# Channel stage of a two-layer metaformer: the sum with y nine tiles ahead, the gate product at the end of TensorE's step, and the indirect loads two a tile

### What does this kernel compute?

```python
# y below is the output of layer 0's scan; t are tokens (image, place, channel)
x = x + y                                        # "x2", the sum that the kernel makes in the channel stage
x = x + blur(_ln_c(x))                           # "x3"; blur: 4x4 taps over the 64x64 places, a channel at a time
t = _to_tokens(x)
n = _ln_t(t)
logits = einsum('bsd,ed->bse', n, gate_w) + gate_b
probs = softmax(logits, axis=1)                  # over the 4096 places
vals, idx = top_k(probs.transpose(0, 2, 1), 8)   # for each image and expert
gathered = take_along_axis(n, idx)               # the chosen tokens
pooled = einsum('bked,bke->bed', gathered, vals) # goes to the experts in the next stage
```

### What does the change do?

Six things move. GpSimd adds y at distance 9 instead of 7, and the pipeline starts 9 steps ahead instead of 7. The loads of x are issued for tile c+11 instead of c+9, and those of y six steps sooner. TensorE's gate product stands at the end of its step, for tiles c-4 and c-3 in even steps, instead of at the start for tiles c-6 and c-5. VectorE's logits come in odd steps, one step sooner for each tile, and all that follows from them once a pair (the parts of the top, the places, the masks, the weights) one step sooner too. The eight indirect loads are issued two a step, in steps 7 to 10, instead of eight in step 8; their use is in step 11 instead of 12. The loop of SyncE is entered in the same way, but fewer of its rounds are in the loop and more stand unrolled behind it.

```diff
--- before.py
+++ after.py
@@ -364,14 +364,14 @@
 
 
 
-        LOGITS_AT = {(2 * q + 6) % PT: q for q in range(IMG_TILES)}
+        LOGITS_AT = {(2 * q + 5) % PT: q for q in range(IMG_TILES)}
         QUARTER = T // 4
-        PART_TOP_AT = {9: 0, 13: 1, 1: 2, 5: 3}
-        MASK_AT = {9: 0, 10: 1, 11: 2, 12: 3}
-        TOP_AT, EXP_AT, PLACE_AT, MARK_AT, GATHER_AT, CHOSEN_AT, SUM_AT, POOLED_AT, STORE_AT = 5, 6, 6, 8, 8, 12, 13, 14, 14
+        PART_TOP_AT = {8: 0, 12: 1, 0: 2, 4: 3}
+        MASK_AT = {8: 0, 9: 1, 10: 2, 11: 3}
+        TOP_AT, EXP_AT, PLACE_AT, MARK_AT, GATHER_AT, CHOSEN_AT, SUM_AT, POOLED_AT, STORE_AT = 4, 5, 5, 7, (7, 8, 9, 10), 11, 12, 13, 13
 
         def pipeline_c(eng, step):
-            pipeline(eng, step, 2 * PT, PT, 7, PT)
+            pipeline(eng, step, 2 * PT, PT, 9, PT)
 
         def wait_c(eng, s, r, c, **kw):
             wait(eng, s, r, c, unroll=2 * PT, **kw)
@@ -384,7 +384,7 @@
         def coming_pair(r, c):
 
             m = c % PT
-            pair = 2 * r + c // PT - (1 if m < 6 else 0)
+            pair = 2 * r + c // PT - (1 if m < 5 else 0)
             return (pair if not isinstance(r, int) or 0 <= pair < PAIRS else None), m
 
 
@@ -982,18 +982,22 @@
                     for img in range(2):
                         sp.dma_start(rows_c[img * E:(img + 1) * E, k, :], root_dram[k, img, :].partition_broadcast(E))\
                           .then_inc(rows_c_loaded[k], 16)
-                if has(9) and c >= -1:
-
-                    if not isinstance(r, int) or c >= 7:
-                        wait_c(sp, gated, r, c - 7)
+                if has(11) and c >= -3:
+
+                    if not isinstance(r, int) or c >= 5:
+                        wait_c(sp, gated, r, c - 5)
                         sp.sem_inc(passed, 1)
-                    load(r, c + 9)
-                if has(PT - c % PT) and c % PT < IMG_TILES and c >= 0:
-
-                    if not isinstance(r, int) or c >= PT:
-                        wait_c(sp, x2_ready, r, c // PT * PT - 1)
+                    if not isinstance(r, int) or c >= -3:
+                        wait_c(sp, x2_ready, r, c + 3)
                         sp.sem_inc(passed, 1)
-                    load_y(r, c // PT + 1, c % PT)
+                    load(r, c + 11)
+                d = c + 6
+                if has(PT - d % PT + 6) and d % PT < IMG_TILES and d >= 0:
+
+                    if not isinstance(r, int) or d >= PT:
+                        wait_c(sp, x2_ready, r, d // PT * PT - 1)
+                        sp.sem_inc(passed, 1)
+                    load_y(r, d // PT + 1, d % PT)
                 pair, m = pair_of(r, c)
                 if pair is not None and m == STORE_AT:
                     sp.wait_ge(masked, 4 * pair + 8)
@@ -1002,7 +1006,7 @@
                            else prob_dram[bass.ds(pair, 1), :, :].rearrange("a p n -> p (a n)"))
                     sp.dma_start(dst, prob[:]).then_inc(prob_stored, 16)
 
-            pipeline(sp, step, 2 * PT, PT, 9, PT)
+            pipeline(sp, step, 2 * PT, PT, 38, PT)
             for k in range(4):
                 sp.wait_ge(x3_stored[k], 16 * (TILES // 4))
             sp.wait_ge(prob_stored, 16 * PAIRS + 16)
@@ -1024,14 +1028,6 @@
 
             def step(r, c, has):
                 pair, m = pair_of(r, c)
-                if has(-6) and c % 2 == 0:
-
-                    n = c - 6
-                    wait(pe, logits_ready, r, n // 2 - 1, unroll=PT)
-                    for img in range(2):
-                        wait_c(pe, x3_ready, r, n + img)
-                        pe.matmul(p_gates[img * E:(img + 1) * E, :], gates_c[:], x_ring[:, (n + img) % PT, :],
-                                  start=True, stop=True).then_inc(gated, 1)
                 if has(-2):
                     n = c - 2
                     wait_c(pe, x3_ready, r, n)
@@ -1062,6 +1058,14 @@
                                        band_cols[:, lo - s * P + P:hi - s * P + P],
                                        start=(s == reach[0]), stop=(s == reach[-1]), skip_group_check=True)
                     mm.then_inc(blurred, 1)
+                if has(-4) and c % 2 == 0:
+
+                    n = c - 4
+                    wait(pe, logits_ready, r, n // 2 - 1, unroll=PT)
+                    for img in range(2):
+                        wait_c(pe, x3_ready, r, n + img)
+                        pe.matmul(p_gates[img * E:(img + 1) * E, :], gates_c[:], x_ring[:, (n + img) % PT, :],
+                                  start=True, stop=True).then_inc(gated, 1)
                 if pair is not None and m == SUM_AT + 1:
 
                     pe.wait_ge(weight_ready, pair + 1)
@@ -1171,9 +1175,9 @@
                         wait_c(pool, minus_ready, r, c + 5)
                         pool.tensor_tensor(shift_c[:, c % 4, :], minus_c[:, k, :], root[:, c % 4, 0:SUB], ALU.mult)\
                             .then_inc(shift_c_ready, 1)
-                if has(7):
-
-                    n = c + 7
+                if has(9):
+
+                    n = c + 9
                     if n % PT < 2:
                         b = 2 * (n // PT) + n % 2
                         alone(pool, y_loaded[b % 4], 16 * IMG_TILES * (r + b // 4 + 1))
@@ -1183,14 +1187,16 @@
                     y_rows = y_ring[:, n // PT % 2 * 2 + n % 2, :].rearrange("p (s r) -> p r s", r=IMG_H)[:, rows, :]
                     pool.tensor_tensor(x_rows, x_rows, y_rows, ALU.add).then_inc(x2_ready, 1)
                 pair, m = pair_of(r, c)
-                if pair is not None and m == GATHER_AT:
-
-                    alone(pool, row_ready, pair + 1)
-                    for k in range(4):
-                        alone(pool, token_stored[k], 16 * 4 * (pair + 1))
-                    if not isinstance(pair, int) or pair:
-                        alone(pool, pool_turned, 2 * pair + 1)
-                    for k in range(8):
+                if pair is not None and m in GATHER_AT:
+                    part = GATHER_AT.index(m)
+
+                    if part == 0:
+                        alone(pool, row_ready, pair + 1)
+                        for k in range(4):
+                            alone(pool, token_stored[k], 16 * 4 * (pair + 1))
+                        if not isinstance(pair, int) or pair:
+                            alone(pool, pool_turned, 2 * pair + 1)
+                    for k in range(2 * part, 2 * part + 2):
                         pool.indirect_dma_start(
                             out=chosen_rows[:, k, :], out_offset=None, in_=token_dram[(c // PT - 1) % 2][:, :],
                             in_offset=bass.IndirectOffsetOnAxis(ap=row[:, k:k + 1], axis=0)).then_inc(rows_landed, 16)
@@ -1301,13 +1307,13 @@
                 if coming is not None and m in PART_TOP_AT:
                     k = PART_TOP_AT[m]
                     alone(dve, logits_ready, 8 * coming + 2 * k + 2)
-                    dve.max(part_top[:, k, :], logits[:, (c - 6) // PT % 2, k * QUARTER:(k + 1) * QUARTER])\
+                    dve.max(part_top[:, k, :], logits[:, (c - 5) // PT % 2, k * QUARTER:(k + 1) * QUARTER])\
                        .then_inc(part_top_ready, 1)
                 if not late and has(0):
                     add_blur()
-                if has(-6) and c % 2 == 0:
-
-                    n = c - 6
+                if has(-5) and c % 2 == 1:
+
+                    n = c - 5
                     q = LOGITS_AT[c % PT]
                     if q == 0:
                         if not isinstance(coming, int) or coming:
@@ -1315,7 +1321,7 @@
                     wait_c(dve, gated, r, n + 1)
                     wait(dve, rows_c_loaded[n // 2 % 2], r, n // 4, per=32, unroll=PT // 2)
                     dve.sem_inc(passed, 1)
-                    dve.tensor_tensor(logits[:, (c - 6) // PT % 2, q * TOK:(q + 1) * TOK], p_gates, rows_c[:, n // 2 % 2, :],
+                    dve.tensor_tensor(logits[:, (c - 5) // PT % 2, q * TOK:(q + 1) * TOK], p_gates, rows_c[:, n // 2 % 2, :],
                                       ALU.mult).then_inc(logits_ready, 1)
                 pair, m = pair_of(r, c)
                 if pair is not None:
```

### Where does the old version spend its time?

How to read it: one execution, slowest core, us unless ns; L and a number is a source line. 1 busy time by engine, 2 the same in 40 slices (tenths; PEclk the granted TensorE clock), 3 DMA queues, 4 the chain that set the end, 5 groups by cost and what they waited for, 6 DMA issues and landing times. The chain is left out here.

```text
span 5122.6 us, 77282 instructions
## 1 busy us (share of the span) xinstructions
PE 4349.1 (85%) x15969; PEld 2402.9 (47%) x15969; DVE 4026.2 (79%) x12736; ACT 1733.7 (34%) x3883; POOL 2081.0 (41%) x2516
## 2 busy tenths in 40 slices
PE   8999999999999999999988856777777777844777
PEld 4444444444444444444433325555565555622333
DVE  8999999999999999999986755877878787841444
ACT  2222222222222222222216744555555555620000
POOL 3333333333333333333320006777777777730000
PEclk9999999999999999999998977889898998967666
DMA  2333333333333333333339996878777787759999
GB/s 75 110 103 100 108 95 109 93 109 92 111 93 108 107 96 111 92 107 95 109 92 373 394 397 223 254 224 250 232 242 244 234 251 223 249 177 353 367 413 383
DMA packets 497497, 973.40 MB, mean 190 GB/s; under 512 B 111216, under 2 KB 113712, under 8 KB 484848
## 3 DMA queue, kind: packets, MB, share of 16 engines
q1 hardware_dynamic: 492528, 960.58, 57.6%
q0 software_dynamic: 4608, 9.58, 0.8%
HBM read 530.62 MB, written 439.35 MB: 189 GB/s over the span
## 5 line engine op out<-in xcount | busy, mean ns | idle before, releaser
L546 PE MATMUL psum<-basis,herm 128*128 128x512 f32 x4608 | 2146.5, 593 | 0.0
L546 PEld LDWEIGHTS psum<-basis,herm 128*128 128x128 f32 x4608 | 820.6, 191 | 737.0 <-issue 671.4
L702 DVE SCALAR_TENSOR_TENSOR basis<-z,basis 128x512 f32<-128x512 f32 x1792 | 1127.6, 676 | 0.0
L597 ACT ACTIVATE z<-psum 128x512 f32<-128x512 f32 x256 | 152.8, 597 | 1938.0 <-PE psum L532 1938.0
L625 POOL TENSOR_TENSOR rstd<-var_eps,minus_half 128x4 f32<-128x4 f32 x512 | 680.3, 1329 | 40.2
L623 POOL TENSOR_TENSOR var_eps<-moments,eps_t 128x4 f32<-128x4 f32 x256 | 141.0, 551 | 1339.7 <-DVE moments L680 908.6
L1060 PE MATMUL psum<-band,blur_in 128*128 128x320 f32 (+4 forms) x2944 | 656.2, 376 | 0.0
L1060 PEld LDWEIGHTS psum<-band,blur_in 128*128 128x128 f32 x2944 | 535.1, 207 | 111.2 <-issue 21.2
L1103 ACT ACTIVATE blur_in<-blur_in,shift_c,root 128x128 f32<-128x128 f32 x1024 | 421.3, 482 | 393.3 <-POOL shift_c L1172 393.2
L675 DVE BATCH_NORM_STATS2 sub_stats<-psum 128x6 f32<-128x128 f32 x2048 | 451.6, 281 | 2.9 <-PE psum L563 1.7
L1168 POOL TENSOR_TENSOR root<-var_sum,half 128x8 f32<-128x8 f32 (+1 forms) x263 | 424.4, 1614 | 1.7 <-POOL minus_c L1162 0.6
(11 more groups left out here) (140 smaller groups left out, 5295.9 us busy)
## 6 DMA issues: line engine op xcount, KB each, us to landing
chunk<-wx_dram SPq DMA_DIRECT2D x40, 2048.0 KB, 19.7
token_dram<-tokens SPq DMA_DIRECT2D x256, 260.0 KB, 5.3
x_in<-in_x_dram SPq DMA_DIRECT2D x256, 256.0 KB, 3.0
x_dram<-x SPq DMA_DIRECT2D x256, 256.0 KB, 2.0
rstd_rows<-rstd_dram SPq DMA_DIRECT2D x256, 256.0 KB, 3.5
wx_dram<-wx SPq DMA_DIRECT2D x32, 2048.0 KB, 6.6
y_dram<-chunk SPq DMA_DIRECT2D x32, 2048.0 KB, 18.8
x_ring<-x_dram SPq DMA_DIRECT2D x256, 256.0 KB, 4.5
```

The lines of the kernel that those rows point to most:

```text
L546: mm = pe.matmul(p_conv[c % 2][:], herm[:, k, :], basis[:, c % 2, k, :], start=(k == 0), stop=(k == DEG))
L702: dve.scalar_tensor_tensor(basis[:, k, d, :], z2[:, k, :], float(CENTRE[d]), basis[:, k, d - 2, :], ALU.subtract, ALU.mult).then_inc(basis ...
```

### How fast was the old version?

| | before |
|---|---|
| median of 3 runs | 5118.37 us (5114.72 to 5118.91) |
| the profiled execution, its own time | 5124.5 us |
| its span in the trace | 5122.6 us |
| mean granted clock of TensorE | 0.917 |
| busy in the span: TensorE, VectorE, ScalarE, GpSimd | 4349.1, 4026.2, 1733.7, 2081.0 us |
| busy from 3100 to 3400 us (channel stage): TensorE, VectorE, ScalarE, GpSimd | 235.76, 226.81, 177.59, 237.72 us |
| the same from 3700 to 4000 us | 230.94, 236.38, 172.72, 230.83 us |

### What happened to the run time?

The kernel now needs 2.7% more time.

| | before | after |
|---|---|---|
| median | 5118.64 us (5114.72 to 5119.36, 4 runs) | 5251.3 us (5248.11 to 5257.32, 4 runs) |
| ratio to before, 95% interval | | 1.0268 [1.0255, 1.0281] |
| span of the profiled execution | 5122.6 us | 5245.9 us |
| mean granted clock of TensorE | 0.917 | 0.910 |
| busy in the span: TensorE, VectorE, ScalarE, GpSimd | 4349.1, 4026.2, 1733.7, 2081.0 us | 4421.3, 4030.0, 1744.5, 2100.4 us |

The change makes the kernel 133 us slower. VectorE's own work did not grow (4026.2 and 4030.0 us); it waits longer. TensorE ran the same instructions 72 us longer, at a lower granted clock.

What follows compares the result with a forecast made beforehand. The prediction took VectorE to set the channel stage's pace. 16 pairs times (4 - 2 - 0.5) = 24 us saved gave 5094 us, range 5040 to 5145 us.

Steps and rivals of the forecast that it cites:

- VectorE sets the pace, by its waits: Channel stage: VectorE sets the pace; its instructions leave no gaps except named waits, which name what stands behind them.
- Fewer waits behind GpSimd's indirect loads, 4 us a pair: VectorE before the blur's addition and channel moments: two thirds of 76.4 us, 6.1 us a pair, go; 4 us a pair saved.
- The row's round trip, 2 us a pair more: VectorE before the logits: the row's 10 us store and load starts two tiles ahead, not three; 2 us a pair more.
- GpSimd's loads ending one tile before their use, 0.5 us a pair: GpSimd's indirect loads in the channel stage now end one tile before their use; costs 0.5 us a pair.
- The y loads give nothing by themselves: The y loads leave the crowded tiles of the channel stage; no gain by themselves.
- The way to the other side: Channel stage: kernel ends slower, chance 0.25; at worst 80 us more, 5198 us; with half of that, 5155 us.
- The rival: Row's trip binds each light tile, five a pair at about 1.3 us; a third of gather's wait freed; slower 0.25.

### Why was the prediction wrong?

It forecast 5094 us within 5040 to 5145, and the kernel took 5251.3 us, 133 us more than before. The main cause is that VectorE, in front of the logits, waits for a row that goes out to DRAM and back: 252.3 us instead of 75.3. Point by point:

- **VectorE sets the pace, by its waits: right, as far as the runs show.** Its busy time stayed (4026.2 and 4030.0 us), and the waits that changed most add up to 125 us, beside 123.3 us between the two profiled spans. That alone would hold for any engine whose work stays the same. What shows it is that the time fell by 161 us when one wait was taken from VectorE and nothing from its work. That all its waits are named was not so: from 3100 to 4200 us of the trace before, 22.7 us in front of the logits and 29.4 us in front of the token moments had no releaser.
- **Fewer waits behind GpSimd's indirect loads, 4 us a pair: right in size, but it was no gain by itself.** With all parts in, VectorE stood 22 us instead of 94 in front of the blur's addition and the channel moments, 4.5 us a pair. With the loads split and nothing else changed, these waits fell by only 21 us of 94, and the kernel got 28 us slower (ratio 1.0055 [1.0038, 1.0072]). With y added nine tiles ahead, its loads sooner, and the indirect loads left together, they fell by 43 us and the kernel got 38 us slower. The prediction put most of these waits on the eight indirect loads in a row; splitting them freed less than a quarter. In both kernels other waits took the place of those that went.
- **The row's round trip, 2 us a pair more: this step failed, and it is the main cause.** The root of the token variance goes to DRAM and comes back as a row, and the change gives this trip two tiles of time instead of three. VectorE's wait in front of the logits rose from 75.3 to 252.3 us, 11 us a pair. With the logits alone moved one tile sooner the kernel took 5228.3 us, 108 us more than before. With all parts of the change in and VectorE taking the row one product ahead, so that nothing waits for the trip (the logits are then others), it took 5090.2 us, 161 us less, and the wait was 9.8 us. With all of the change but the logits' new step it took 5166.2 us, 85 us less.
- **Why that term was so small.** The size of the trip was about right: the prediction had 10 us for store and load, and over the 98 products that waited in the changed kernel the logits came 10.4 us (median) behind the issue of the store. What it did not do is to set the trip beside the work of the tiles. Two light tiles (those with little but the tile's own work) have 7.1 us of work, so a trip of 10 us leaves 2.9 us of waiting for every two of them. In the trip looked at closely there were 12.3 us from the addition before the store to the logits: 1.6 us until the store was issued, 6.0 us until the row's loads, of which the store's landing took 5.8, and 4.7 us until the logits. That leaves 5.2 us of waiting, 0.94 and 4.28 us in front of two products in a row. The prediction also counted the 25.2 us that the profile put down to the row's loads and left out the 22.7 us in the same stretch that had no releaser. Both are the same wait: with the row one product ahead both kinds went, and where one without a releaser was looked at, before and after the change, it ended 0.15 us behind the landing of the row.
- **GpSimd's loads ending one tile before their use, 0.5 us a pair: too small.** The weights waited 44.5 us instead of 9.6, 2.2 us a pair. With the logits a tile later and all else as changed, where the row was waited for less (64.0 us), it was 109.8 us, 6.3 us a pair more than before; it is the largest of the waits that made a loss of 48 us out of the rest of the change.
- **The y loads give nothing by themselves: close.** Issued four steps later, with all else as changed, the kernel took 5240.7 us, 11 us less.
- **The way to the other side was the right one and too weak.** The rival was the row's trip binding in each light tile, five a pair at 1.3 us. In the whole stage it bound in 98 of 128 products, six of eight in a pair, at 2.6 us on average (252.3 us over 98 waits), and the time passed even the rival's worst case of 5198 us.
- **Two sums.** Half of the rival's 80 us gives 5158 us, not 5155. And the 1100 us looked at hold 12 pairs and not 12.5 (96 stores of the root, eight a pair), so that 76.4 us are 6.4 us a pair and not 6.1. Neither changes the forecast by more than a few us.

The parts do not add: alone they cost 108 us (logits), 38 us (y nine tiles ahead, with the gate product at the end of TensorE's step) and 28 us (gathers), 174 us together, and the change cost 133. Some 10 us of the 174 are counted twice: with the gate product at the end of the step, as in the first two, VectorE waits 0.9 us a pair for the last product of the pooling. The weights' wait is 44.5 us in the changed kernel and 109.8 us where the row is waited for less. This fits GpSimd and ScalarE catching up while VectorE waits for the row, which no run shows by itself.

The Trainium skill, "DMA: Bandwidth & Descriptors", section "Two DMAs through the same engine are not ordered", says that a transfer which reads what another wrote must wait, on the issuing engine, for the other's completion semaphore. This kernel does so, and the trace shows the price: 6.0 us between the root's store and the issue of the loads, of which the landing of the store took 5.8 us. The same page, section "Anatomy of one DMA — SWDGE (gpsimd) path", puts about 2 us of fixed cost on each transfer, most of it the receipt of the last written byte, for GpSimd's queue. The trace agrees that size is not what counts here, though its figure is higher on SyncE's queue: the root's 4 KB took 3.4 us to land in the median of the changed kernel, the 256 KB of an x tile 4.1 us.

### What carries over to other kernels?

When a stage of a pipeline is moved closer to its source, write down the whole trip of each input that goes through memory (until the store is issued, its landing, the load, its landing) and compare it with the work of the shortest tiles between, not of the mean tile. A wait without a releaser in front of an instruction that has a named wait elsewhere belongs into the same sum until a run says otherwise. Where a long block of one engine is cut into pieces so that others need not wait for it, look at who uses the last piece: here the indirect loads, split over four steps, ended just before their use, and VectorE waited there instead.

### What did the runs show that was not expected?

A wait of VectorE for one input had shortened its waits for others by about a third of its own length: with the row taken one product ahead, 242 us of waiting went and the kernel was 161 us faster. And GpSimd's instructions were at times longer beside VectorE's mask, which reads two tiles of SBUF. These are lines of the timeline of the changed kernel:

```profile
3551.01 1.34 DVE L1278 SCALAR_TENSOR_TENSOR prob<-logits,prob 128x1024 f32<-128x1024 f32 x1
3551.43 1.82 POOL L1200 DMA_INDIRECT chosen_rows<-token_dram,row  x1 [0.16 <-issue]
3553.56 0.95 POOL L1200 DMA_INDIRECT chosen_rows<-token_dram,row  x1 [0.30 <-issue]
...
3558.42 1.01 POOL L1200 DMA_INDIRECT chosen_rows<-token_dram,row  x1 [0.16 <-issue]
3558.52 1.22 DVE L1278 SCALAR_TENSOR_TENSOR prob<-logits,prob 128x1024 f32<-128x1024 f32 x1
```

The load at 3551.43 runs beside a mask and takes 1.82 us, the next one without it 0.95 us; the one at 3558.42 overlaps a mask too and takes 1.01 us, so it is no fixed price. The Trainium skill, "GPSIMD Engine Reference", section "1. Specifications", names GpSimd's SBUF interfaces as shared with VectorE, with contention where a VectorE instruction has two SBUF inputs. The first pair of lines agrees, the last does not show it; no run here measured it by itself.
